# Query rows in five scratch slots, and layer two's routed results as plain loads added by GpSimd

## The chip, the cores and the metric

One core of one Trainium2 chip runs the whole program. The metric is the device time of one execution in microseconds (us); the time of a kernel is the median of its runs. A profiled execution is one run of its own, recorded by the hardware profiler.

## The reference

The program is two layers on x of 64 batches x 128 rows x 128 columns. The layer norm has no weights.

```python
x = x + xattn0(layernorm(x), side, memory=ctx)   # 16 heads of 8; keys: 128 side rows and 120 context rows
x = x + moe(layernorm(x))                        # 8 experts, the two best per token
x = x + xattn1(layernorm(x), ctx)                # 16 heads of 8; keys: 120 context rows
x = x + lora_moe(layernorm(x))                   # 8 small experts, the two best per token, gelu
```

An attention projects q, k and v, scales q by 8 ** -0.5, takes a softmax over the keys for each head, weighs v with it and projects once more. The expert layer computes `silu(a) * g @ w2` for the two chosen experts of each token and adds the two results, weighted by their gates.

## The kernel before, in words

The 64 batches are 16 groups of four (`GB = 4`, `NG = 16`). The program has four stages one after the other, with a barrier of all engines between them: attention of layer one with the routing of its tokens (`attention_layer` with `first`, and `Router`), the experts (`expert_tiles`, 135 tiles of 128 routed rows), attention of layer two (`attention_layer` again), and the small experts (`adapter_layer`). All loops over groups are unrolled.

In `attention_layer` every engine runs `step(g)` for g from -4 on. In one step an engine works on several groups at once: scores, exponents and weighted values of group g, maxima of the scores of group g+1, projections and stacks of groups g+2 and g+3, loads of groups g+3 to g+5, output projection of group g-1. The order of TensorE (PE), ScalarE (ACT) and VectorE (DVE) inside a step is written out by hand in `jobs` and `UNIT`; GpSimd (POOL) and SyncE (SP) follow the order of their own `step`.

The scores need more than bf16, so q and k are each split into three bf16 parts (`NPART = 3`). The nine products of parts are laid one under the other in the contraction: a head has 8 dimensions, and a stack has 8 x 9 rows for them with some spare rows, 122 rows in all (`q_st`, `k_st`). Rows `a, a+5, a+10, ...` of the query stack, 24 of them for each of a = 0, 1, 2, are filled by one DMA each (`load_q`, L337 to L340); the same rows of the key stack by `load_k` (L332 to L335).

[...] So the parts go through scratch in HBM: `q_parts` is written to `q_scr` by `write_q` (L327 to L330), and `load_q` reads it back. A group has two pairs of batches (`pr`). For a pair, `q_scr[p, pr, a, k]` has 3 x 3 slots: the first index is the part, the second a copy. `write_q` writes all three parts three times, once for each copy k; `load_q(a)` then reads the three equal copies of part a. That is three writes of 192 KB and three loads of 192 KB a pair.

SP's step in layer two (L347 to L396) is in this order: wait until the keys of g+2 are written and its queries are split by POOL, `write_q(0)`, `write_q(1)`, `load_k(0)`, `load_q(0)` (which waits until the first pair is written), the store of group g-1, `load_x` of g+5, `load_src` of g+4, `write_k` of g+3, `load_k(1)`, `load_q(1)`. In layer one the keys of g+2 are written first. `evac` of the job QP on ACT (L543 to L547) also waits until the queries of the group before are written, since it overwrites `q_parts`.

The two results of the experts for each token lie in `ys` in HBM. In layer two, x has to get them before its statistics. `add_routed` (L425 to L435) issues a DMA from POOL's queue for each of the two choices (`TOP = 2`): it reads 256 KB of `ys` and adds it to `x_t` in SBUF (`accum_op`). The second waits for the first. POOL's step in layer two is: split of the queries of g+2 (L412 to L418, about 3 us), `add_routed(g+4, 0)`, split of the keys of g+3, variance of g+3 (L498, L500), `add_routed(g+4, 1)`, the bias added to x of group g (L519). `statistics` on DVE (L671 to L684) waits for the second.

The maxima of each row of scores (DVE, L708) are turned by PE and sent to rows 120 and 121 of the query stack by two small DMAs of ACT's queue (`send_shifts`, L566 to L572); the scores of the group (PE, L852) wait for them. `load_src` (L281) brings the context that PE needs for the keys (L819).

Of the kernel before, what the change touches and what calls it, by code (L numbers as in the profile page):

```python
# [6 lines left out]
BF16 = mybir.dt.bfloat16  # L7
I32 = mybir.dt.int32
ACT = mybir.ActivationFunctionType
ALU = mybir.AluOpType  # L10
AX = mybir.AxisListType

B, S, D = 64, 128, 128
# [3 lines left out]
GB = 4  # L17
# [10 lines left out]
STACK_ROWS = SHIFT_ROW + 2  # L28
HALF = H // 2


# [53 lines left out]
def attention_layer(nc, x_in, x_out, side_t_in, ctx_in, ctx_t_in, layer, consts, route, stacks, ys=None, expert_w=None,  # L85
# [23 lines left out]

    q_scr = nc.dram_tensor(tag + "q_rows", (2, 2, NPART, NPART, DH, H, 2, S), BF16, kind="Internal").ap()  # L110
    k_scr = nc.dram_tensor(tag + "k_rows", (2, 2, NPART, DH, H, 2, NK), BF16, kind="Internal").ap()
# [59 lines left out]
    with ExitStack() as c:  # L171
# [43 lines left out]
        stored = two(lambda p: sem(f"stored{p}"))  # L215
        if not first:
            routed_added = [two(lambda p: sem(f"routed_added{p}{k}")) for k in range(TOP)]
        k_written = sem("k_written")
# [43 lines left out]
        def _(sp):  # L262
            def load_x(gl):
                q = gl.par
                emptied(sp, gl + -NX, "OP")
                if not first:
                    wait(sp, routed_added[0][q], gl.pair * 16)
                sp.dma_start(x_t[gl.n % NX][:], x_in[gl.n]).then_inc(x_loaded[q], 16)

            def load_ctx(gl):  # L270
# [29 lines left out]
            def step(g):  # L300
# [26 lines left out]
                def write_q(pr):  # L327
                    for k in range(NPART):
                        sp.dma_start(q_scr[p, pr, :, k].rearrange("a d h b s -> (d h) a (b s)"),
                                     q_parts[:, :, 2 * pr:2 * pr + 2].rearrange("r a b s -> r a (b s)")).then_inc(q_written[pr], 16)  # L330

# [5 lines left out]
                def load_q(pr):  # L337
                    wait_apart(sp, q_written[pr], (g2.n + 1) * 16 * NPART, passed)
                    for a in range(NPART):
                        sp.dma_start(q_st[p][a:TERM_TOP:ROW_STEP, pr].rearrange("r h b s -> r (h b s)"),  # L340
                                     q_scr[p, pr, a].rearrange("c d h b s -> (c d) (h b s)")).then_inc(st_loaded[p][pr], 16)

# [39 lines left out]
                if g_next.exists:  # L382
                    if not first and g_next.n == 1:
                        load_x(g4)
                    load_x(g_next)
                if first:
                    if g3.exists:
                        load_src(g3)
                else:
                    if g4.exists:  # L390
                        load_src(g4)
                    if g3.exists:
                        write_k(g3)
# [12 lines left out]
        def _(pool):  # L406
# [18 lines left out]
            def add_routed(g4, k):  # L425

                if not g4.exists:
                    return
                if k == 0:
                    pool.wait_ge(x_loaded[g4.par], (g4.pair + 1) * 16)  # L430
                else:
                    pool.wait_ge(routed_added[0][g4.par], (g4.pair + 1) * 16)
                rows = bass.ts(g4.n * TOP + k, S * GB)
                pool.dma_start(x_t[g4.n % NX][:], ys[rows].rearrange("(s b) d -> s b d", b=GB),
                               accum_op=ALU.add).then_inc(routed_added[k][g4.par], 16)  # L435

# [96 lines left out]
        def _(act):  # L533
            def evac(g, k, job):
# [6 lines left out]
                if name == "QP":  # L541

                    wait(act, q_split, gj.n)  # L543
                    for pr in range(2):
                        wait(act, q_written[pr], gj.n * 16 * NPART)
                    for dst in (qf[:], q_parts[:, 0]):
# [71 lines left out]
        def _(dve):  # L618
# [50 lines left out]
            def statistics(g3, part):  # L669
                if part == 0:  # L670
                    if first:  # L671
                        dve.wait_ge(x_loaded[g3.par], (g3.pair + 1) * 16)
                    else:
                        dve.wait_ge(routed_added[1][g3.par], (g3.pair + 1) * 16)
                    wait(dve, aggregated, g3.n)
# [1109 lines left out]
```

## Time and profile before

| | |
|---|---|
| runs, us | 1621.14, 1621.58, 1639.67; median 1621.58 |
| profiled execution | 1629.65 us, span 1627.9 us, mean granted clock 0.932 |
| busy, us of the span | PE 1388.4 (85%), DVE 1091.2 (67%), ACT 874.4 (54%), POOL 870.7 (53%) |
| DMA over the span | 183990 packets, 239.30 MB, mean 147 GB/s |
| SP's queue (q1) | 164608 packets, 209.51 MB, 42.8% of 16 engines' span |
| POOL's queue (q0) | 13024 packets, 25.91 MB, 6.5% |
| query rows to scratch | 192 DMAs of 192 KB, 4.0 us to landing |
| query rows to the stacks | 192 DMAs of 192 KB |
| routed results added to x | 32 DMAs of 256 KB on POOL's queue |

The profile tells for each engine the time it was busy; matmuls are pipelined, so a busy PE is not one at its peak. "Granted clock" is the share of full speed that TensorE's clock had. Behind an instruction of the timeline, in brackets, stands how long its engine sat idle before it and what ended that. Times of the timeline are in us from the start of the span. Layer one's first group reaches its maxima at about 36 us, layer two's at about 1095 us; the stretches 120 to 600 us and 1120 to 1400 us lie inside the two layers.

### The profile page before, as it was taken

The page shows a single profiled execution, that of the slowest core. Times are in us where ns is not written, and L with a number is a line of the kernel's source. Part 1 is how long each engine was busy: PE and PEld are TensorE (multiplying, and loading weights), DVE is VectorE, ACT ScalarE, POOL GpSimd, SP SyncE. Part 2 cuts the span into 40 slices and gives each one's busy share as a digit, 9 for nine tenths or more (in the row PEclk, how much of TensorE's full clock was granted, in tenths as well). Part 3 has the DMA queues.
Part 4 walks back from the last instruction along what each step waited for, and adds up shares of the span by engine and source line. Part 5 has one row for each costly group of instructions (what it writes and reads, how often), then busy time and mean ns, then how long its engine had stood idle before and what let it go on. Part 6 is the DMA issues. An engine that isn't in the chain of part 4 may idle for free. (4 is left out here: it accounts for less than half of the span.)

```text
span 1627.9 us, 46512 instructions
## 1 busy us (share of the span) xinstructions
PE 1388.4 (85%) x16805; PEld 1122.0 (69%) x16805; DVE 1091.2 (67%) x3395; ACT 874.4 (54%) x1634; POOL 870.7 (53%) x1021
## 2 busy tenths in 40 slices
PE   1789988989998988827999999827999999979998
PEld 0477766666666666617999998815777777757776
DVE  6779777777777776443644444446888888757776
ACT  1366665666656654615655555414666666634444
POOL 4447677777777764554666666624444444112221
PEclk9799999999999999858999999957999999989999
DMA  6677766665566552041222222168889988411221
GB/s 185 184 203 223 209 186 184 176 176 180 175 177 193 174 155 70 25 167 52 63 61 59 59 59 58 54 175 236 248 254 264 254 246 236 150 46 66 77 71 53
DMA packets 183990, 239.30 MB, mean 147 GB/s; under 512 B 37744, under 2 KB 147184, under 8 KB 176608
## 3 DMA queue, kind: packets, MB, share of 16 engines
q1 hardware_dynamic: 164608, 209.51, 42.8%
q0 software_dynamic: 13024, 25.91, 6.5%
q8 instruction: 131, 2.15, 0.6%
q10 hardware_dynamic: 6144, 1.06, 0.4%
q14 instruction: 83, 0.68, 0.1%
HBM read 148.34 MB, written 87.00 MB: 145 GB/s over the span
## 5 line engine op out<-in xcount | busy, mean ns | idle before, releaser
L708 DVE TENSOR_REDUCE L_neg_max<-L_ps_mx 128x2 f32<-128x496 f32 (+1 forms) x768 | 495.2, 660 | 183.9 <-PE L_ps_mx L865 142.0
L587 ACT ACTIVATE L_p<-L_ps_sc 120x512 f32<-120x512 f32 (+1 forms) x768 | 420.8, 599 | 288.1 <-PE L_ps_sc L852 255.1
L865 PE MATMUL L_ps_mx<-stack_k,stack_q 118*128 118x248 bf16 (+1 forms) x2048 | 308.7, 255 | 51.9 <-DMA stack_q<-L_q_rows 26.0
L852 PE MATMUL L_ps_sc<-stack_q,stack_k 122*120 122x128 bf16 (+1 forms) x3072 | 310.1, 225 | 24.5 <-DMA stack_q<-L_mT 12.5
L852 PEld LDWEIGHTS L_ps_sc<-stack_q,stack_k 122*120 122x120 bf16 (+1 forms) x3072 | 246.5, 125 | 92.9 <-issue 45.4
L885 PE MATMUL L_ps_o<-L_p,L_v 120*9 120x128 f32 (+1 forms) x6144 | 245.5, 284 | 20.6 <-issue 18.0
L865 PEld LDWEIGHTS L_ps_mx<-stack_k,stack_q 118*128 118x128 bf16 x2048 | 151.4, 101 | 105.7 <-DVE L_neg_max L708 41.8
L885 PEld LDWEIGHTS L_ps_o<-L_p,L_v 120*9 120x9 f32 (+1 forms) x6144 | 150.0, 93 | 75.9 <-issue 53.3
L1440 DVE TENSOR_TENSOR M_hT<-M_act_a,M_ps_g 128x384 f32<-128x384 f32 x135 | 74.8, 554 | 129.8 <-issue 76.5
L1231 POOL DMA_INDIRECT routed_in<-R_xn,R_slot x128 | 127.3, 995 | 39.5 <-issue 32.2
L1363 POOL DMA_INDIRECT routed_out<-M_y,M_x x135 | 132.2, 979 | 27.3 <-issue 21.1
L1409 ACT COPY M_w<-stack_k 128x768 f32 x135 | 112.1, 832 | 57.6 <-PE M_ps_g L1386 31.4
L1359 POOL COPY M_w<-stack_q 128x384 f32 x135 | 68.2, 505 | 96.7 <-PE M_ps_y L1395 84.9
L1414 ACT ACTIVATE M_act_a<-M_ps_a 128x384 f32<-128x384 f32 x135 | 66.3, 491 | 95.0 <-PE M_ps_a L1386 84.6
L1386 PE MATMUL M_ps_a<-M_xT,M_w 128*128 128x128 f32 x810 | 113.4, 276 | 0.0
L1386 PE MATMUL M_ps_g<-M_xT,M_w 128*128 128x128 f32 x810 | 113.2, 276 | 0.0
L412 POOL TENSOR_TENSOR L_rem<-L_kf,L_k_parts_sb 128x512 f32<-128x512 f32 (+1 forms) x30 | 36.8, 1227 | 142.5 <-ACT L_k_parts_sb L552 142.5
L1395 PE MATMUL M_ps_y<-M_w,M_hT 128*128 128x128 f32 x810 | 112.6, 275 | 0.0
L412 POOL TENSOR_TENSOR L_rem<-L_qf,L_q_parts_sb 128x512 f32<-128x512 f32 x30 | 34.9, 1162 | 137.7 <-ACT L_q_parts_sb L547 137.7
L1058 POOL TENSOR_SCALAR R_xn<-L_out,R_mv,R_rstd 128x128 f32<-128x128 f32 x120 | 94.2, 795 | 19.6 <-DMA routed_in<-R_xn,R_slot 19.0
L1386 PEld LDWEIGHTS M_ps_g<-M_xT,M_w 128*128 128x128 f32 x810 | 101.9, 193 | 0.0
L1386 PEld LDWEIGHTS M_ps_a<-M_xT,M_w 128*128 128x128 f32 x810 | 101.6, 192 | 0.0
(193 smaller groups left out, 2395.5 us busy)
## 6 DMA issues: line engine op xcount, KB each, us to landing
L_q_rows<-L_q_parts_sb SPq DMA_DIRECT2D x192, 192.0 KB, 4.0
stack_q<-L_q_rows SPq DMA_DIRECT2D x192, 192.0 KB
stack_k<-L_k_rows SPq DMA_DIRECT2D x96, 372.0 KB
stack_k<-L_k_rows SPq DMA_DIRECT2D x96, 180.0 KB
L_k_rows<-L_k_parts_sb SPq DMA_DIRECT2D x32, 372.0 KB
M_x<-routed_in SPq DMA_DIRECT2D x135, 66.0 KB
x<-L_out SPq DMA_DIRECT2D x32, 256.0 KB
L_x<-routed_out POOLq DMA_DIRECT2D x32, 256.0 KB
```

The costliest lines, as they stand in the source:

```text
L587: nc.scalar.activation(p_t[t][u % 2][:, quarter * 4 * S:(quarter + 1) * 4 * S], ps_sc[n % NSC][0:KEYS[t], :], ACT.Exp).then_inc(sc_read, 1)
L708: nc.vector.tensor_reduce(neg_max[:, b, kk * HPB:(kk + 1) * HPB], v, AX.X, ALU.max, negate=True).then_inc(max_read, 1)
L852: last = mm(ps_sc[n % NSC][0:KEYS[t], j * S:(j + 1) * S], k_st[p][:, b // 2, h, b % 2, k0:k0 + KEYS[t]], q_st[p][:, b // 2, h, b % 2], sta ...
L865: last = mm(ps_mx[i % NMX][:, j * NK:(j + 1) * NK], q_st[p][0:TERM_TOP, b // 2, h, b % 2], k_st[p][0:TERM_TOP, b // 2, h, b % 2], start=Tr ...
L885: last = mm(ps_o[r:r + DH + 1, col:col + S], v_t[t][p][:, b, h, :], p_t[t][u % 2][:, j * S:(j + 1) * S], start=(t == 0), stop=(t == NT - 1))
L1058: last = vec.tensor_scalar(self.xn[g.par][:, k, b, 0:D], self.out_t[g.par][:, b], self.mv[:, b, 0:1], self.rstd[:, b:b + 1], ALU.subtract, ...
L1231: self.nc.gpsimd.indirect_dma_start(out=self.route.xs, out_offset=bass.IndirectOffsetOnAxis(ap=self.slot[g.par][:, b, k:k + 1], axis=0), i ...
L1363: nc.gpsimd.indirect_dma_start(out=ys, out_offset=bass.IndirectOffsetOnAxis(ap=token_row, axis=0), in_=y_t[ts % NY][:], in_offset=None).th ...
L1386: last = nc.tensor.matmul(out[:, k * S:(k + 1) * S], w1[th % NW][:, half + k * 128:half + (k + 1) * 128], xT[p][:], start=True, stop=True)
L1395: last = nc.tensor.matmul(ps_y[p][:, 0:D], hT[p][:, k * S:(k + 1) * S], w2[ty % NW][:, k * D:(k + 1) * D], start=(k == 0), stop=(k == FC - 1))
L1409: nc.scalar.copy(w1[tw % NW][:], w1_all[:, bass.ds(e_w * W1, W1)]).then_inc(w1_ready, 1)
L1440: nc.vector.tensor_tensor(hT[p][:], act_a[p][:], ps_g[p][:, 0:FC * S], ALU.mult).then_inc(hT_ready, 1)
```

## The change

`q_scr` gets five slots a pair in place of nine: the parts 0, 1, 2 and then 0, 1 again. `write_q` writes all three parts to slots 0 to 2, and the first two again to slots 3 and 4: two DMAs of 192 and 128 KB. `load_q(a)` reads the slots a, a+1, a+2, so that the rows of stack a hold the parts a, a+1, a+2 (modulo 3) against the key parts 0, 1, 2. All nine products are there as before. Waits on `q_written` count two DMAs in place of three.

In layer two, `load_x` of SP now also loads both routed results of the group, 512 KB in one DMA, to a new tile `routed_t` (two of them, by the group's parity), after a wait until both results of the group two before have been added. `add_routed` on POOL becomes a `tensor_tensor` add of 128 x 512 f32 for each choice. The load of the first context in layer two (`load_src` of group 0) moves between the loads of x of group 0 and of group 1.

```diff
+Q_SLOTS = 2 * NPART - 1
+Q_WRITES = 2
...
-    q_scr = nc.dram_tensor(tag + "q_rows", (2, 2, NPART, NPART, DH, H, 2, S), BF16, kind="Internal").ap()
+    q_scr = nc.dram_tensor(tag + "q_rows", (2, 2, Q_SLOTS, DH, H, 2, S), BF16, kind="Internal").ap()
...
         if not first:
+            routed_t = two(lambda p: sb(f"routed{p}", [S, TOP, GB, D]))
+            routed_loaded = two(lambda p: sem(f"routed_loaded{p}"))
             routed_added = [two(lambda p: sem(f"routed_added{p}{k}")) for k in range(TOP)]
...
                 if not first:
-                    wait(sp, routed_added[0][q], gl.pair * 16)
+                    wait(sp, routed_added[0][q], gl.pair)
                 sp.dma_start(x_t[gl.n % NX][:], x_in[gl.n]).then_inc(x_loaded[q], 16)
+                if not first:
+                    wait(sp, routed_added[1][q], gl.pair)
+                    rows = ys[gl.n * TOP * S * GB:(gl.n + 1) * TOP * S * GB]
+                    sp.dma_start(routed_t[q][:], rows.rearrange("(k s b) d -> s k b d", k=TOP, b=GB)).then_inc(routed_loaded[q], 16)
...
                 def write_q(pr):
-                    for k in range(NPART):
-                        sp.dma_start(q_scr[p, pr, :, k].rearrange("a d h b s -> (d h) a (b s)"),
-                                     q_parts[:, :, 2 * pr:2 * pr + 2].rearrange("r a b s -> r a (b s)")).then_inc(q_written[pr], 16)
+                    for slot0, n in ((0, NPART), (NPART, Q_SLOTS - NPART)):
+                        sp.dma_start(q_scr[p, pr, slot0:slot0 + n].rearrange("a d h b s -> (d h) a (b s)"),
+                                     q_parts[:, 0:n, 2 * pr:2 * pr + 2].rearrange("r a b s -> r a (b s)")).then_inc(q_written[pr], 16)
...
-                    wait_apart(sp, q_written[pr], (g2.n + 1) * 16 * NPART, passed)
+                    wait_apart(sp, q_written[pr], (g2.n + 1) * 16 * Q_WRITES, passed)
                     for a in range(NPART):
                         sp.dma_start(q_st[p][a:TERM_TOP:ROW_STEP, pr].rearrange("r h b s -> r (h b s)"),
-                                     q_scr[p, pr, a].rearrange("c d h b s -> (c d) (h b s)")).then_inc(st_loaded[p][pr], 16)
+                                     q_scr[p, pr, a:a + NPART].rearrange("c d h b s -> (c d) (h b s)")).then_inc(st_loaded[p][pr], 16)
...
                     if not first and g_next.n == 1:
                         load_x(g4)
+                        load_src(g4)
                     load_x(g_next)
...
-                    if g4.exists:
+                    if g4.exists and g4.n > 0:
                         load_src(g4)
...
                 if k == 0:
                     pool.wait_ge(x_loaded[g4.par], (g4.pair + 1) * 16)
+                    pool.wait_ge(routed_loaded[g4.par], (g4.pair + 1) * 16)
                 else:
-                    pool.wait_ge(routed_added[0][g4.par], (g4.pair + 1) * 16)
-                rows = bass.ts(g4.n * TOP + k, S * GB)
-                pool.dma_start(x_t[g4.n % NX][:], ys[rows].rearrange("(s b) d -> s b d", b=GB),
-                               accum_op=ALU.add).then_inc(routed_added[k][g4.par], 16)
+                    pool.wait_ge(routed_added[0][g4.par], g4.pair + 1)
+                x = x_t[g4.n % NX]
+                nc.gpsimd.tensor_tensor(x[:], x[:], routed_t[g4.par][:, k], ALU.add).then_inc(routed_added[k][g4.par], 1)
...
-                        wait(act, q_written[pr], gj.n * 16 * NPART)
+                        wait(act, q_written[pr], gj.n * 16 * Q_WRITES)
...
-                        dve.wait_ge(routed_added[1][g3.par], (g3.pair + 1) * 16)
+                        dve.wait_ge(routed_added[1][g3.par], g3.pair + 1)
```

## Rows read from the trace of the kernel before

**Rows 1.** Windows: length, busy (instructions) by engine, granted clock, DMA share, GB/s
```profile
120.00:600.00 480.00, 434.19 (x6293) 334.72 (x6292) 367.49 (x1149) 296.27 (x604) 347.07 (x383) 0.94 0.62 185
1060.00:1120.00 60.00, 25.51 (x115) 14.16 (x116) 31.54 (x71) 9.18 (x15) 21.03 (x25) 0.56 0.78 202
1120.00:1400.00 280.00, 268.25 (x4164) 214.15 (x4163) 227.18 (x592) 186.52 (x359) 134.08 (x146) 0.99 0.87 247
```

**Rows 2.** Waits of PE, 1120 to 1400 us: total us, times, longest
```profile
PE L_ps_sc L852 <- DMA stack_q<-L_mT: 10.0, 16, 1.1
PE L_misc L819 <- DMA L_srcT<-in_ctx_t: 3.6, 2, 2.8
```

**Rows 3.** Waits of PE, 120 to 600 us
```profile
PE L_ps_o L885 <- issue: 17.2, 47, 1.0
```

**Rows 4.** Timeline of POOL and PE in layer one (start, us, instruction)
```profile
403.97 1.10 POOL L1231 DMA_INDIRECT routed_in<-R_xn,R_slot  x1 [0.18 <-issue]
...
432.86 1.10 POOL L1231 DMA_INDIRECT routed_in<-R_xn,R_slot  x1 [0.17 <-issue]
...
409.80 0.85 PE L1203 MATMUL L_misc<-C_wT,R_xnT 128*128 128x24 f32 x7 [0.92 <-issue]
...
438.60 0.64 PE L885 MATMUL L_ps_o<-L_p,L_v 120*9 120x128 f32 x4 [0.44 <-issue]
```

**Rows 5.** DMA queues and issues, 1120 to 1400 us
```profile
q1 hardware_dynamic: 55093, 61.79, 70.5%
q0 software_dynamic: 3456, 6.29, 14.8%
...
L_q_rows<-L_q_parts_sb SPq DMA_DIRECT2D x84, 192.0 KB, 4.0
...
stack_q<-L_mT ACTq DMA_DIRECT2D x56, 8.0 KB, 4.5
```

**Rows 6.** DMA issues, 120 to 600 us (last column: median us to landing)
```profile
stack_q<-L_mT ACTq DMA_DIRECT2D x48, 8.0 KB, 3.2
```

**Rows 7.** Timeline of SP's queue in one step of layer two
```profile
1204.46 4.66 SPq L329 DMA_DIRECT2D L_q_rows<-L_q_parts_sb  x6
...
1215.66 0.53 SPq L281 DMA_DIRECT2D L_srcT<-in_ctx_t  x1
```

**Rows 8.** Groups by form, 1120 to 1400 us: busy, mean ns, idle before
```profile
L708 DVE TENSOR_REDUCE L_neg_max<-L_ps_mx 128x4 f32<-128x480 f32 x221 | 142.5, 650 | 46.7 <-PE L_ps_mx L865 46.5
...
L434 POOL DMA_DIRECT2D L_x<-routed_out x24 | 21.7, 905 | 0.0
...
L412 POOL TENSOR_TENSOR L_rem<-L_qf,L_q_parts_sb 128x512 f32<-128x512 f32 x13 | 15.1, 1162 | 111.4 <-ACT L_q_parts_sb L547 111.4
```

**Rows 9.** Timeline, entry of layer two
```profile
1069.60 0.66 DVE L733 TENSOR_TENSOR L_k_parts_sb<-L_rem,L_k_parts_sb 128x480 bf16<-128x480 f32 x1
...
1071.87 0.87 DVE L678 BATCH_NORM_STATS2 L_stats<-L_x 128x6 f32<-128x128 f32 x4 [1.61 <-DMA L_x<-routed_out]
...
1083.21 1.55 SPq L329 DMA_DIRECT2D L_q_rows<-L_q_parts_sb  x3
...
1089.20 2.22 SPq L340 DMA_DIRECT2D stack_q<-L_q_rows  x3
...
1095.12 0.98 PE L865 MATMUL L_ps_mx<-stack_k,stack_q 118*128 118x120 bf16 x8 [1.47 <-DMA stack_q<-L_q_rows]
...
1096.89 0.69 ACT L547 ACTIVATE L_qf<-L_misc,C_bias 128x512 f32<-128x512 f32 x1 [14.19 <-DMA L_q_rows<-L_q_parts_sb]
...
1115.41 0.38 PE L865 MATMUL L_ps_mx<-stack_k,stack_q 118*128 118x120 bf16 x4 [1.85 <-DMA stack_q<-L_q_rows]
```

**Rows 10.** Timeline, entry of layer one
```profile
23.64 1.48 SPq L329 DMA_DIRECT2D L_q_rows<-L_q_parts_sb  x3
...
36.06 1.01 PE L865 MATMUL L_ps_mx<-stack_k,stack_q 118*128 118x248 bf16 x4 [15.67 <-DMA stack_q<-L_q_rows]
...
68.22 0.59 PE L865 MATMUL L_ps_mx<-stack_k,stack_q 118*128 118x248 bf16 x2 [3.46 <-DMA stack_q<-L_q_rows]
```

## The prediction

> **What bounds the kernel now.** I read the windows first, then PE's waits in each attention layer, then the DMA queues of layer two, then the timelines of the two entries.
>
> The windows [rows 1] show three different stages. Inside layer two, PE is busy for 268.25 of 280 us at a granted clock of 0.99. PE is the bound there, and 11.75 us of idle time is all that a faster supply can give back in that stretch. The DMA engines are at 0.87, next to full. Inside layer one PE is busy for 434.19 of 480 us, with the DMA engines at 0.62. In the entry of layer two (1060 to 1120 us) PE is busy for 25.51 of 60 us with DMA at 0.78: there a chain of transfers and small steps sets the time.
>
> PE's idle time inside layer two is mostly a wait for DMA [rows 2]: 10.0 us in 16 waits for the row shifts on ACT's queue, none over 1.1 us, and 3.6 us in two waits for the context. The query rows do not appear in that stretch: their loads arrive in time. PE's largest wait inside layer one is "issue", 17.2 us in 47 pieces [rows 3], so PE waits for nothing that the profile shows. These pieces come in bursts some 3 to 6 us behind the first of four scatters of POOL [rows 4]: a scatter at 432.86, a stall that ends at 438.60; a scatter at 403.97, a stall that ends at 409.80. Query writes lie beside the first of these bursts and not beside the second, so I do not count the bursts as theirs.
>
> **The change part by part.** The sums are made against the profiled execution, 1629.65 us (span 1627.9 and 1.75 us around it). It is 8.1 us (0.5%) above the median of the runs; a saving is carried over to the median in us.
>
> *DMA work in layer two.* In 1120 to 1400 us, 84 query writes of 192 KB are 16.5 MB [rows 5]. Two of 192 and 128 KB in place of three of 192 leave 5/9, so 7.3 MB go. SP's queue took 70.5% for 61.79 MB, 1.14 points a MB, so this is 8.4 points of the engines' time. The accumulating DMAs took 14.8% for 6.29 MB, 2.35 points a MB, twice as dear. As plain loads at 1.14 the same bytes take 7.2 points, so 7.6 more are saved. The DMA share should fall from 0.87 to about 0.71. SP issues four writes in place of six at 0.78 us each (4.66 / 6 [rows 7]) and one load of about 0.5 us more: 1 us a step less, which SP spends waiting.
>
> *The row shifts.* Their median landing is 4.5 us at a DMA share of 0.87 [rows 5] and 3.2 us at 0.62 in layer one [rows 6]. On the line between, 0.71 gives 3.7 us, 0.8 us sooner. The mean wait is 10.0 / 16 = 0.63 us, so most waits would go. The bounds are 0 and 10.0 us. The new 512 KB load goes out just ahead of the context's load [rows 7], close behind the shifts' issue, and keeps the engines full at that moment, so I take 6 us.
>
> *The adds on POOL.* The nearest row is POOL's 128 x 512 f32 subtraction, 1162 ns [rows 8]. Two a group replace two DMA issues of 905 ns: about 0.5 us more a group. POOL was idle for 111.4 us ahead of the query split alone, over 8 us a group, and that covers it: 0 us. Without the cover it would be 16 x 0.5 = 8 us; below 0 nothing is to be had, since nobody waits for POOL inside the layer. Behind the first add are queued POOL's key split and SP's write of the keys. The add waits for x and the routed rows. SP issues them just before the context's load at 1215.66 [rows 7]. The add follows POOL's query split, as SP's query writes do, and those come at 1204.46 and one step later; a step is 20 us (four shift DMAs a group, 56 in 280 us [rows 5]). So the loads have some 9 us to land: they have time.
>
> *SP's new wait* is for the adds of the group two before, made by POOL in the step before, some 20 us earlier; behind it are queued the context load, the key write and the second pair's stacks. It costs 0 unless POOL slips a whole step, for which its 8 us of idle time a group leave no reason.
>
> *Entry of layer two.* Four terms, along [rows 9].
> 1. The statistics of group 0 begin at 1071.87, 1.61 us after DVE was free, because the second accumulation had just landed. DVE's key split ends at 1069.60 + 0.66 = 1070.26 and stands ahead of them in DVE's order. However fast the adds, no more than 1.6 us is gained. I take 1.6.
> 2. The first query write goes out at 1083.21 and has landed at 1089.20: 6.0 us for 576 KB. 256 KB less at 202 GB/s [rows 1] is 1.3 us, and one issue less is 0.5 us: 1.8 us. Bounds 0.5 and 3.
> 3. ACT's next query copy waits for the second pair's write until 1096.89, idle for 14.19 us. It gets terms 1 and 2 and again 1.3 us: 4.7 us earlier.
> 4. The next group's maxima wait for their rows until 1115.41, behind one more write: 1.3 us more.
> That makes 6.0 us by 1115; bounds 2 and 9.
>
> *Entry of layer one.* The first maxima wait at 36.06 for rows whose write was issued at 23.64, and the second group's at 68.22 [rows 10]. Each has one write of 256 KB less ahead of it, 1.3 us. Part of the second may be lost in the work between, so of 2.6 us I take 2.0; bounds 0 and 4.
>
> *Inside layer one* the write is as much shorter, but PE does not wait for it: 0; it is a rival below. *The context* waits (3.6 us) get 512 KB of routed rows ahead of them and lose as much of query writes: 0, bounds below. The load that moves at the start of layer two has 512 KB more ahead of it, about 2.5 us at 202 GB/s if the keys wait for it; I leave that inside the bounds of the entry.
>
> Sum: 6 + 6 + 2 = 14 us. 1629.65 - 14 = 1615.7 for a profiled execution, and 1621.6 - 14 = 1607.6 for the median, 0.9% less.
>
> **The rivals.**
>
> *A: the shifts stay late.* Their wait hangs on the burst of loads that follows their issue, which the change makes longer by 512 KB. Against it speaks that the accumulation, in flight at the same time, was twice as dear a byte. Only the entries gain: 1621.6 - 8 = 1613.6.
>
> *B: the bursts inside layer one do shrink.* One of the two bursts a group lies beside the query writes. If it goes whole, most of the 17.2 us [rows 3] goes too: 1607.6 - 15 = 1592.6. Against it: the second burst has no query write beside it [rows 4].
>
> *C: slower, by the context.* In SP's queue the 512 KB of routed rows stand directly ahead of the context for PE's key projection (L819), issued at 1215.66 [rows 7]. At 247 GB/s [rows 1] they take 2.1 us. PE was late for the context twice already [rows 2], so its margin is thin. If nothing made up for it, 13 groups would pay 2.1 us: 27 us less 8 for the entries, 1640.6. It decides once the margin is under 2.1 us in most groups. Against it: 512 KB of query writes ahead in the same queue, and the accumulations, are gone.
>
> *D: slower, by DVE held up under the adds.* The 32 adds of 1.16 us are 37 us; if each held DVE for its whole length and PE behind it, the time would be 1607.6 + 37 = 1644.6. The row speaks against it: 221 reductions of DVE took 650 ns in the mean [rows 8] in a stretch in which POOL was busy for 134 of 280 us [rows 1], and DVE has 53 us of idle time there. It decides where DVE's work on two SBUF operands, or its x norm, falls under an add. The Trainium skill ("SBUF — State Buffer", section "SBUF: two separate sides") states a rule of this sort: GpSimd and VectorE share one pair of SBUF ports, and whoever takes it keeps it to the end of the instruction. It names copies, casts and scalar operations of VectorE, and those with two SBUF inputs; the reductions from PSUM, which are most of DVE's time here, showed no such hold.
>
> *E: the change does not shorten the chain.* If landing time were fixed and not by the byte, the entry would gain the issues alone: about 1 us, and with no gain for the shifts 1620.
>
> **How the numbers follow.** Forecast 0.45, A 0.24, B 0.12, C 0.08, D 0.04, E 0.07. The forecast's own range is 1600 to 1615 (bounds 2 to 9, 0 to 10, 0 to 4). The range 1590 to 1626 holds it, A, E and half of B, and leaves out some 0.18: C, D and B's far half. About 2% is what a measurement of this kernel can tell from no change, so below 1589.1 or above 1654. Faster by more: half of B and a tail of the forecast, 0.08. Slower by more: a tail of C and D, 0.03. Within: 0.89.
>
> **What would show it right or wrong.** In the profile after: 128 query writes, q1 near 201 MB, and POOL's queue 8.4 MB lighter; the DMA share inside layer two near 0.71; the shifts' median landing under 4 us there and PE's wait for them near 4 us in place of 10.0; the first maxima of layer two some 3 to 4 us earlier from the start of the layer, the next group's about 6; POOL's adds at 1.16 us; layer one's issue waits as before. Wrong would be a wait of PE for the context or of DVE under an add in every group (C, D), a shift landing still at 4.5 us (A), issue waits cut by half (B), or a saving over 28 us.

## The result, and the profile after

The changed kernel takes 1637.13 us (median of 42 runs, 1620.27 to 1651.55), the kernel before 1629.29 us (42 runs beside them, 1612.18 to 1644.54). The ratio is 1.0055, with an interval from 1.0037 to 1.0073 (it leaves out runs more than 1.5% above the fastest of their kernel, so it is not quite the quotient of the two medians): the change makes the kernel about 0.55% slower, 9 us. I had forecast 14 us faster, 1607.6 us, with a range up to 1626. The three runs of before that I was shown (1621.58) lie below the later median, but the change lies beyond the range with them too: 1.0055 x 1621.58 = 1630.5.

The profiled execution of after took 1642.66 us, its span is 1640.9 us at a mean granted clock of 0.928. That is 13.0 us longer than the span before, so it shows the loss somewhat larger than the medians do.

What the change does to the DMA work is as forecast. SP's queue moves 201.12 MB in place of 209.51, POOL's 17.51 in place of 25.91, and 64 + 64 query writes stand in place of 192. The windows of after, beside [rows 1] (length, busy by engine, granted clock, DMA share, GB/s):

```profile
120.00:600.00 480.00, 424.31 (x6076) 327.52 (x6067) 353.92 (x1109) 288.44 (x587) 334.07 (x369) 0.93 0.56 164
1060.00:1120.00 60.00, 22.90 (x99) 12.48 (x99) 34.17 (x70) 6.43 (x11) 23.94 (x25) 0.54 0.53 164
1120.00:1400.00 280.00, 258.90 (x3959) 205.32 (x3958) 217.80 (x574) 181.62 (x346) 138.28 (x144) 0.98 0.70 218
```

In layer two the DMA share fell from 0.87 to 0.70 (I had worked out 0.71), and in layer one from 0.62 to 0.56. Yet PE is busy for less of both stretches: 258.90 us in place of 268.25, and 424.31 in place of 434.19. The second window starts in other work than before, since layer two starts some 7 us later, so its busy times are not compared.

The DMA queues and issues of after in 1120 to 1400 us, beside [rows 5] (last column: median us to landing):

```profile
q1 hardware_dynamic: 43497, 59.90, 68.4%
...
L_q_rows<-L_q_parts_sb SPq DMA_DIRECT2D x26, 192.0 KB, 2.4
L_q_rows<-L_q_parts_sb SPq DMA_DIRECT2D x26, 128.0 KB, 2.3
...
stack_q<-L_mT ACTq DMA_DIRECT2D x54, 8.0 KB, 3.3
```

The query writes land in 2.4 us in place of 4.0, and the median shift in 3.3 us in place of 4.5. By the medians everything is sooner. PE's waits in the same stretch, beside [rows 2] (total us, times, longest), say otherwise:

```profile
PE L_ps_sc L861 <- DMA stack_q<-L_mT: 14.8, 11, 1.8
PE L_misc L828 <- DMA L_srcT<-in_ctx_t: 4.8, 1, 4.8
```

PE waits longer for the shifts: 14.8 us in place of 10.0, in fewer and longer waits. The context costs one wait, which ends at 1126.99, when the layer has just started. PE's waits inside layer one, 120 to 600 us, beside [rows 3]:

```profile
PE L_ps_mx L874 <- DVE L_neg_max L717: 18.3, 18, 2.7
PE L_ps_o L894 <- issue: 17.2, 42, 1.1
PE L_misc L1208 <- POOL R_xn L1067: 8.5, 6, 2.5
```

The issue waits are 17.2 us as before. The two others are what grew: the wait for DVE's maxima was 8.3 us in 15, the wait for POOL's normalized rows of the router 1.0 us in 2.

**Where the 13 us are.** PE projects the queries of each group once (L815 before, L824 after), so the starts of these matmuls in PE's timeline mark the pace, group by group; the 17th is the first of layer two.

| from, to | before, us | after, us | gain |
|---|---|---|---|
| start to 6th group (entry of layer one) | 181.47 | 173.17 | +8.3 |
| 6th to 7th group | 40.53 | 44.26 | -3.7 |
| 7th to 16th group (9 groups) | 367.69 | 379.81 | -12.1 |
| 16th group to first load of x in layer two | 469.63 | 469.40 | +0.2 |
| that load to 20th group (entry of layer two) | 77.67 | 77.43 | +0.2 |
| 20th to 31st group (11 groups) | 225.15 | 231.89 | -6.7 |

These sum to -13.8, and the rest of the program gives 0.8 back. PE's busy time tells how much of a loss is waiting and how much is PE at a lower granted clock: in the nine groups of layer one it is 332.0 us in place of 330.2 (clock 0.924 and 0.930), so 10.3 of the 12.1 us are waiting; in the eleven groups of layer two it is 217.1 in place of 214.9 (clock 0.985 and 1.00), so 2.2 of the 6.7 us are not. Three things happened: the entry of layer one gained more than forecast; all of it and more was lost in the groups of layer one that have scatters beside them; and the steady part of layer two lost where I had forecast a gain.

**Layer two.** One first pair of after, in the timeline of SP, ACT and PE (start, us, instruction, idle time before it and what ended that):

```profile
1265.41 0.46 SPq L276 DMA_DIRECT2D L_routed<-routed_out  x1
1265.91 0.47 SPq L289 DMA_DIRECT2D L_srcT<-in_ctx_t  x1
1266.47 1.43 SPq L332 DMA_DIRECT2D L_k_rows<-L_k_parts_sb  x2
1266.58 0.51 ACTq L580 DMA_DIRECT2D stack_q<-L_mT  x1
1267.13 0.79 ACTq L580 DMA_DIRECT2D stack_q<-L_mT  x1
1270.82 1.08 PE L824 MATMUL L_misc<-L_xnT,C_w 128*128 128x512 f32 x2
1273.07 0.43 PE L861 MATMUL L_ps_sc<-stack_q,stack_k 122*120 122x128 bf16 x4 [1.17 <-DMA stack_q<-L_mT]
```

The two small shifts go out on ACT's queue 1.2 us behind the 512 KB of routed rows on SP's (0.5 to 1.2 us in the eleven groups that have routed rows there). PE's scores start 5.9 us behind the second shift's issue, and PE has then waited 1.17 us. The second pair's shifts have no such load ahead of them and are not waited for: the eleven waits all stand at the first pair of a group. The median over 54 shifts hides that. Taken apart by the traces, the second shift of a first pair lands 5.5 us behind its issue before and 6.05 in after (medians), while that of a second pair, beside which before issued an accumulating DMA of 256 KB, came down from 4.0 to 2.6. In the last group with a context load, which has no routed rows ahead of it, the first pair's second shift of after lands in 3.8 us.

**Layer one.** The step of after that answers to the one at 432.86 in [rows 4], in the timeline of SP, POOL, DVE and PE:

```profile
434.25 2.97 SPq L337 DMA_DIRECT2D L_q_rows<-L_q_parts_sb  x4
434.39 1.10 POOL L1240 DMA_INDIRECT routed_in<-R_xn,R_slot  x1 [0.17 <-issue]
...
437.32 2.22 SPq L342 DMA_DIRECT2D stack_k<-L_k_rows  x3
...
444.33 3.14 POOL L1067 TENSOR_SCALAR R_xn<-L_out,R_mv,R_rstd 128x128 f32<-128x128 f32 x4 [2.41 <-DMA routed_in<-R_xn,R_slot]
447.62 0.63 PE L1208 MATMUL L_misc<-C_ident,R_xn 128*128 128x128 f32 x4 [1.21 <-POOL R_xn L1067]
453.41 1.26 DVE L717 TENSOR_REDUCE L_neg_max<-L_ps_mx 128x2 f32<-128x496 f32 x2 [4.23 <-remote]
454.14 0.39 PE L874 MATMUL L_ps_mx<-stack_k,stack_q 118*128 118x248 bf16 x2 [2.66 <-DVE L_neg_max L717]
```

The same step of before, SP and POOL:

```profile
432.72 4.85 SPq L329 DMA_DIRECT2D L_q_rows<-L_q_parts_sb  x6
...
437.68 2.23 SPq L334 DMA_DIRECT2D stack_k<-L_k_rows  x3
...
441.32 3.15 POOL L1058 TENSOR_SCALAR R_xn<-L_out,R_mv,R_rstd 128x128 f32<-128x128 f32 x4 [0.90 <-DMA routed_in<-R_xn,R_slot]
```

Two writes fewer let SP go on to the loads of the key stacks (three of 372 KB) 2.9 us behind the first scatter, where it was 4.8 us before. They now run beside the scatters. POOL, which can normalize the next rows only when the scatters have read the old ones, starts 9.9 us behind the first scatter in place of 8.5. This step is no exception: over the ten such steps between 220 and 620 us the stack loads start 3.0 us behind the first scatter and POOL's rows 10.3 us (medians), where before it was 4.5 and 8.7. PE waits 1.21 us for those rows, and 2.66 us for DVE, which sat in a stall of 4.23 us that the profile puts down to nothing it shows ("remote").

### The profile page after: what moved, and what is told of

It is laid out like the page before. It is cut to its first block and busy times, and to the rows that moved or that the text cites. A ratio compares the mean times of both kernels' runs of the same rounds, so it can differ in the third digit from the quotient of the medians.

```text
span 1640.9 us, 46480 instructions
## 1 busy us (share of the span) xinstructions
PE 1386.3 (84%) x16805; PEld 1124.4 (69%) x16805; DVE 1092.3 (67%) x3395; ACT 875.6 (53%) x1634; POOL 880.3 (54%) x1021
## 3 DMA queue, kind: packets, MB, share of 16 engines
q1 hardware_dynamic: 135168, 201.12, 40.7%
q0 software_dynamic: 8416, 17.51, 3.2%
## 5 line engine op out<-in xcount | busy, mean ns | idle before, releaser
L861 PE MATMUL L_ps_sc<-stack_q,stack_k 122*120 122x128 bf16 (+1 forms) x3072 | 310.7, 226 | 24.0 <-DMA stack_q<-L_mT 16.7
L1372 POOL DMA_INDIRECT routed_out<-M_y,M_x x135 | 132.2, 979 | 28.1 <-issue 22.8
L1067 POOL TENSOR_SCALAR R_xn<-L_out,R_mv,R_rstd 128x128 f32<-128x128 f32 x120 | 94.1, 793 | 35.7 <-DMA routed_in<-R_xn,R_slot 35.2
## 6 DMA issues: line engine op xcount, KB each, us to landing
stack_k<-L_k_rows SPq DMA_DIRECT2D x96, 372.0 KB
L_k_rows<-L_k_parts_sb SPq DMA_DIRECT2D x32, 372.0 KB
```

The lines of the kernel that those rows point to most:

```text
L861: last = mm(ps_sc[n % NSC][0:KEYS[t], j * S:(j + 1) * S], k_st[p][:, b // 2, h, b % 2, k0:k0 + KEYS[t]], q_st[p][:, b // 2, h, b % 2], sta ...
L1067: last = vec.tensor_scalar(self.xn[g.par][:, k, b, 0:D], self.out_t[g.par][:, b], self.mv[:, b, 0:1], self.rstd[:, b:b + 1], ALU.subtract, ...
L1372: nc.gpsimd.indirect_dma_start(out=ys, out_offset=bass.IndirectOffsetOnAxis(ap=token_row, axis=0), in_=y_t[ts % NY][:], in_offset=None).th ...
```

## The experiments

Two theories came out of the traces. **T1**: in layer one the shorter write lets the stack loads start beside the scatters; the groups with scatters pay for it, and the entry's gain is lost. **T2**: in layer two the routed load, issued just ahead of the first pair's shifts, makes them late; its place costs, not its size. The rivals (letters R in the expectations) are other prices of the same parts: the adds on POOL, the overlapping slots that three loads read, a layer one that pays for the shorter write with more than the entry gives.

"Period" is the mean time of a group of layer two (20th to 31st); "nine groups" are the 7th to 16th of layer one; "POOL for scatters" is the wait in the page's row of `R_xn`, and in brackets the part of it that stands ahead of the rows of the first choice: a step scatters four times for the first choice of expert and later four times for the second, and PE reads the rows of the first alone (`self.xn[g.par][:, 0, b, 0:D]` in `Router.fill`); "PE for shifts" is the wait in 1120 to 1400 us. Times are compared with the kernel before, run on the same chip.

| kernel | ratio, interval | 6th group at | nine groups | POOL for scatters (first choice) | period | PE for shifts |
|---|---|---|---|---|---|---|
| before | 1 | 181.5 | 367.7 | 19.0 (13.7) | 20.47 | 10.0 in 16 |
| the change | 1.0055, 1.0037 to 1.0073 | 173.2 | 379.8 | 35.2 (30.6) | 21.08 | 14.8 in 11 |
| the change, once more | 1.0059, 1.0024 to 1.0094 | 172.0 | 376.5 | 27.2 (22.6) | 20.48 | 12.0 in 10 |
| slots only | 1.0036, 1.0003 to 1.0069 | 173.4 | 373.8 | 27.6 (22.8) | 20.17 | 8.1 in 11 |
| routed rows only | 1.0026, 0.9984 to 1.0068 | 179.5 | 367.3 | 17.1 (12.5) | 21.26 | 15.2 in 11 |
| hold | 0.9996, 0.9961 to 1.0031 | 174.4 | 370.4 | 20.0 (0.0) | 20.94 | 14.2 in 10 |
| routed load early | 0.9984, 0.9948 to 1.0019 | 173.4 | 372.0 | 27.6 (22.9) | 19.85 | 4.4 in 6 |
| early, once more | 1.0006, 0.9967 to 1.0044 | 174.0 | 376.5 | 29.5 (24.9) | 20.12 | 5.6 in 8 |
| third write | 1.0008, 0.9971 to 1.0046 | 180.1 | 365.8 | 19.1 (13.9) | 20.63 | 11.9 in 10 |
| hold and early | 0.9846, 0.9805 to 0.9887 | 173.4 | 358.0 | 18.6 (0.0) | 19.80 | 4.5 in 7 |
| hold and early, once more | 0.9890, 0.9861 to 0.9919 | 174.7 | 374.7 | 18.8 (0.0) | 19.76 | 3.7 in 7 |
| layer one as before, layer two slots and early | 0.9923, 0.9884 to 0.9963 | 179.2 | 364.4 | 17.5 (12.3) | 19.76 | 4.2 in 6 |
| the last with hold | 0.9889, 0.9850 to 0.9929 | 175.6 | 368.6 | 29.9 (6.4) | 19.61 | 1.4 in 5 |

The repeats show how far one execution's profile carries: the same kernel's period was 21.08 and 20.48, and the nine groups of "hold and early" 358.0 and 374.7. Of these 16.7 us, 9.3 are PE's own busy time, at a granted clock of 0.952 and 0.909. A profiled execution can also lie off its kernel's median: that of "slots only" took 1620.68 us, 9.5 less than the median. So I draw on a column of profiles only where whole classes of kernels separate in it, and on the ratios for sizes.

**The two parts alone.** Slots only: the accumulating DMAs of before stay, and the tile, its load and the adds go (the first context's load is back in its old place too).

```diff
-                    rows = ys[gl.n * TOP * S * GB:(gl.n + 1) * TOP * S * GB]
-                    sp.dma_start(routed_t[q][:], rows.rearrange("(k s b) d -> s k b d", k=TOP, b=GB)).then_inc(routed_loaded[q], 16)
...
-                nc.gpsimd.tensor_tensor(x[:], x[:], routed_t[g4.par][:, k], ALU.add).then_inc(routed_added[k][g4.par], 1)
+                rows = bass.ts(g4.n * TOP + k, S * GB)
+                pool.dma_start(x_t[g4.n % NX][:], ys[rows].rearrange("(s b) d -> s b d", b=GB),
+                               accum_op=ALU.add).then_inc(routed_added[k][g4.par], 16)
```

> Only the five query slots; the routed results are accumulated by DMA as before. Theory T1 (the stack loads of layer one now start some 2 us earlier and slow the landing of POOL's scatters, so that POOL's R_xn and PE behind it wait): layer one keeps its entry gain (8 us at the sixth query projection) and loses 1 to 1.5 us in each group with scatters; POOL's wait of R_xn for the scatters is near 35 us on the page, not 19. Layer two enters sooner and its shift waits fall below 10.0 us. Total within 0.5% of before, below the whole change by some 6 us. Rival R1 (the whole change is slower because of the adds and routed loads alone): this kernel is 0.5% or more faster than before, and the wait of R_xn stays near 19 us.

Routed rows only: nine slots and three writes in both layers, as before.

```diff
-                    for slot0, n in ((0, NPART), (NPART, Q_SLOTS - NPART)):
-                        sp.dma_start(q_scr[p, pr, slot0:slot0 + n].rearrange("a d h b s -> (d h) a (b s)"),
+                    for k in range(NPART):
+                        sp.dma_start(q_scr[p, pr, :, k].rearrange("a d h b s -> (d h) a (b s)"),
```

> Only the routed results as plain loads and adds; query slots as before. T1 and T2 (in layer two the routed load stands beside the shifts of the next group's first pair and delays their landing): layer one as before (R_xn waits near 19 us for the scatters, groups with scatters 41 us apart); in layer two PE waits over 14 us for the shifts, all in the first pair; about 0.3 to 0.6% slower than before. Rival R2 (the routed part is free or a gain, and all of the loss comes from the query slots): shift waits at or below 10.0 us and a time at or below before.

PE's wait for the shifts in layer two, first slots only, then routed rows only:

```profile
PE L_ps_sc L854 <- DMA stack_q<-L_mT: 8.1, 11, 1.6
```

```profile
PE L_ps_sc L859 <- DMA stack_q<-L_mT: 15.2, 11, 2.5
```

The parts separate by layer. The slots alone shorten layer one's entry by 8 us, lengthen its nine groups by 6, and ease layer two (20.17 a group, in the profile that lies below its median; the ratio, 1.0036, shows no gain over the whole). The routed part alone leaves layer one as it was and makes layer two slower: 21.26 a group, 15.2 us of waits. Neither kernel is faster than before by the times; the second can't be told from no change.

**Moving the routed load.** It is issued behind the query writes and ahead of the first stack loads, some 7 us ahead of the first pair's shifts, from the sixth group on, with everything else of the change kept.

```diff
                         write_q(1)
+                        if (g + 5).exists:
+                            load_routed(g + 5)
...
                         load_k(0)
```

> The whole change, but in layer two the routed load is issued behind the query writes and ahead of the stack loads, out of the burst behind the shifts. T2: PE's wait for the shifts falls from 14.8 us to under 8 us, groups of layer two come from 20.9 to about 20.2 us, 6 to 10 us less than the whole change. Rival R4 (the burst of context, key write and stack loads alone delays the shifts): waits stay at 12 us or more and the time does not move.

> The whole change with the early routed load alone, beside the kernel with both repairs: T1 says that the hold is worth 8 to 14 us more, so this is 0 to 0.5% faster than before. If it is as fast as both repairs, the hold is worth nothing.

PE's wait for the shifts in the first of the two:

```profile
PE L_ps_sc L868 <- DMA stack_q<-L_mT: 4.4, 6, 1.2
```

And the window of 1120 to 1400 us of that kernel, to be laid beside those of before and after:

```profile
1120.00:1400.00 280.00, 274.18 (x4336) 221.09 (x4334) 235.80 (x614) 189.20 (x367) 136.09 (x141) 1.00 0.71 219
```

The same bytes and the same adds, in another place: 4.4 and 5.6 us of waits in place of 14.8 and 12.0, 19.85 and 20.12 us a group in place of 21.08 and 20.48. PE is busy for 274.18 us at a DMA share of 0.71, where after had 258.90 at 0.70, and the first pair's second shift lands in 5.0 us in place of 6.05. The five profiles with the load in its late place have 20.48 to 21.26 a group, all six with it early 19.61 to 20.12. By the times it is worth 0.5 to 0.7% (0.9984 and 1.0006 beside 1.0055 and 1.0059; the intervals of the first two lie apart, those of the repeats overlap). That is T2.

**Holding the stack loads in layer one.** `load_k(0)` of layer one, and with it all that SP issues behind it, waits until the step's four scatters of the first choice have landed.

```diff
+                        if (g + -3).exists:
+                            wait(sp, rt.scattered[(g + -3).par][0], ((g + -3).pair + 1) * GB * 16)
                         load_k(0)
```

> The whole change, but in layer one SP holds the first stack loads of a step until the four scatters of that step have landed. T1: R_xn's wait for the scatters falls from 35 to 19 us or less, groups with scatters come back from 42.2 to 41 us or less apart, and the time falls by 8 to 14 us against the whole change, to just below before. Rival R3 (the stack loads are slower since they read slots three times, or the scatter wait is nothing PE depends on): the wait falls and the time stays as with the whole change, or grows, as the stacks come later.

The step of this kernel that answers to the one shown above, SP and POOL:

```profile
426.71 2.85 SPq L337 DMA_DIRECT2D L_q_rows<-L_q_parts_sb  x4
426.85 1.10 POOL L1242 DMA_INDIRECT routed_in<-R_xn,R_slot  x1 [0.16 <-issue]
...
433.74 2.22 SPq L342 DMA_DIRECT2D stack_k<-L_k_rows  x3
...
434.50 3.13 POOL L1069 TENSOR_SCALAR R_xn<-L_out,R_mv,R_rstd 128x128 f32<-128x128 f32 x4
...
447.12 2.35 POOL L1069 TENSOR_SCALAR R_xn<-L_out,R_mv,R_rstd 128x128 f32<-128x128 f32 x3 [1.22 <-DMA routed_in<-R_xn,R_slot]
```

The stack loads now start 6.9 us behind the first scatter, and POOL goes on 7.7 us behind it without a wait (9.9 with one in after). POOL's wait over the program is 20.0 us, near the 19.0 of before, but it is another wait: none of it stands ahead of the first choice's rows any more, and all of it ahead of the second choice's (447.12 in the lines above), 20.0 us in place of 5.3. The kernel is 0.6% faster than the change. A later start of a load that PE needs costs less than it saves.

**Three writes again, with everything else of the change.** The added write fills slots that no load reads (the loads read slots 0 to 4 of nine); the loads still read overlapping slots.

```diff
-Q_SLOTS = 2 * NPART - 1
-Q_WRITES = 2
+Q_SLOTS = 3 * NPART
+Q_WRITES = 3
...
-                    for slot0, n in ((0, NPART), (NPART, Q_SLOTS - NPART)):
+                    for slot0, n in ((0, NPART), (NPART, NPART), (2 * NPART, NPART)):
```

> The whole change with a third, needless write of all three parts (nine slots, none of the third copy is read beyond what the loads need), so that the writes take as long as before while the loads read overlapping slots. T1 (it is the earlier start of layer one's stack loads that hurts): R_xn's wait for the scatters is back near 19 us, groups with scatters near 40.8 us apart, and the entry gain of layer one (8 us at the sixth query projection) is gone. Rival R5 (reading slots three times makes the loads, and the scatters beside them, slower): the wait stays at 28 to 35 us and the groups at 41.5 us or more. Layer two as with the whole change: about 21 us a group.

The row of `R_xn` on this kernel's page, and then on the page of after (busy, mean ns, idle before and what ended most of it):

```profile
L1067 POOL TENSOR_SCALAR R_xn<-L_out,R_mv,R_rstd 128x128 f32<-128x128 f32 x120 | 94.2, 792 | 19.8 <-DMA routed_in<-R_xn,R_slot 19.1
```

```profile
L1067 POOL TENSOR_SCALAR R_xn<-L_out,R_mv,R_rstd 128x128 f32<-128x128 f32 x120 | 94.1, 793 | 35.7 <-DMA routed_in<-R_xn,R_slot 35.2
```

Writing 512 KB more a group than needed gives the nine groups back (365.8 us) and POOL's wait too. The stack loads start 4.6 us behind the first scatter again (median). By the nine groups and the wait, then, it is not the overlapping reads and not the bytes of the write, but the time at which SP comes to the stack loads; the ratio (1.0008 beside 1.0055) points the same way, though the two intervals overlap. In the profiles, nine groups take 364.4 to 367.7 us in all four with three writes and no hold, and 372.0 to 379.8 in all five with two. The entry's gain goes with it (180.1).

**Both cures, and the cures on layer one as before.** "Hold and early" is the change with both edits above, twice. Then layer one gets its nine slots and three writes back, while layer two keeps five slots and the early load:

```diff
+    Q_WRITES = 3 if first else 2
+    Q_SLOTS = (NPART * NPART if first else 2 * NPART - 1)
```

The fourth of these kernels adds the hold to it.

> The whole change with both repairs: stack loads of layer one held behind the scatters, and the routed load of layer two ahead of the stack loads. T1 and T2 add up: layer one as with the hold alone, groups of layer two at 19.9 us; 0.6 to 0.9% faster than before. Rival R6 (the repairs fight over the same slack, or the hold did nothing): no better than the early routed load alone, 0 to 0.3% faster.

> The whole change with both repairs once more, beside the change itself: 1.3 to 1.8% faster than before if the first measurement holds, 0.6 to 0.9% if the two single gains merely add up; R_xn's wait near 19 us, layer two near 19.8 us a group.

> Layer one exactly as before (nine slots, three writes); layer two with five slots, and with the routed load ahead of the stack loads. T1 (in layer one the entry gain and the loss beside the scatters about cancel): R_xn's wait near 19 us, no entry gain in layer one, and a time within 0.3% of the kernel with five slots in both layers and the early routed load, so 0.2 to 0.6% faster than before. Rival R7 (the slots of layer one cost more than they give, as the run with the slots alone suggests): clearly faster than that kernel, 0.6% or more faster than before.

> Layer one with nine slots and three writes as before, but its stack loads held behind the scatters; layer two with five slots and the early routed load. T1 (the hold only undoes what the earlier start of the loads does): with three writes R_xn's wait was 17.5 us without the hold, so the hold moves little; groups with scatters at 40.5 us, 0.6 to 0.9% faster than before, slower than the kernel with two writes, the hold and the early load by the entry gain of some 6 us. Rival R8 (the hold is a gain of its own): groups with scatters at 39.8 us or less, and a time as good as with two writes and the hold, 1.3% or more faster than before.

> The change as it stands, on the chip of this call: about 0.5% slower than before; R_xn's wait near 30 us, layer two near 21 us a group.

With both cures the kernel is faster than before by 1.5% and, repeated on another chip, 1.1%; the two intervals overlap. It beats both kernels of this case. The single gains had let me expect 0.6 to 0.9%; why both together gave more is not shown. With three writes in layer one and no hold it is 0.9923, where the same kernel with two writes was 0.9984 and 1.0006: so five slots in layer one cost some 0.6 to 0.8% net, with the entry's gain counted (0.9923 reaches to 0.9963 and 0.9984 begins at 0.9948, so the first comparison alone does not settle it; 1.0006 begins at 0.9967). T1 had loss and gain cancel; the loss is rather the larger. With the hold, two writes (0.9846, 0.9890) are as good as three (0.9889): the price of the shorter write is gone once the loads wait for the scatters. With the routed load early, the hold is worth 1.2 and 1.4% on two writes, and on three 0.3%, which the intervals don't tell from nothing.

One expectation did not hold. In the kernel with three writes and the hold, POOL's wait for scatters rose to 29.9 us and the kernel was no slower. The column's brackets say why: 23.5 of these stand ahead of the second choice's rows, which PE does not read, and 6.4 ahead of the first choice's. That part, not the sum, separates the profiles: 22.6 to 30.6 us in the five with two writes and no hold, 12.3 to 13.9 in the four with three, 0.0 to 6.4 in the four with the hold.

## Why the prediction was wrong

**The row shifts, "so I take 6 us".** The sign was wrong. I read the wait as one of the mean DMA share, and scaled the median landing by it; the share came out as worked out (0.70) and so did the median (3.3 us, forecast under 4), and PE waited longer all the same. The shifts of the first pair meet what SP issued within the last microsecond or so, not the mean. I had named the load, put it close behind the shifts' issue, and took 4 of 10 us off for it. I had read that place from one step [rows 7]; in the trace of before the context's load goes out ahead of the first pair's first shift, or with it, in 8 of 12 groups in that stretch. In after the routed load goes out 0.5 to 1.2 us ahead of it, not behind. The runs put the term at a loss of 0.6 us a group in the profile of after and 0.0 in the repeat, and the price of the load's place at 0.4 to 1.2 us a group (20.48 and 21.08 beside 20.12 and 19.85). Rival A named the load and that the shifts stay late, with the burst behind their issue and at too small a price. The Trainium skill has a rule for it ("DMA: Bandwidth & Descriptors", section "Issuing engines are not separate DMA queues"): transfers started by the scalar, sync and GpSimd engines run on the same 16 engines and interleave, whichever engine started them. The trace agrees: 8 KB on ACT's queue landed in 6.05 us in place of 5.5 with 512 KB just ahead on SP's, and in 5.0 with them some 7 us ahead.

**"Inside layer one the write is as much shorter, but PE does not wait for it: 0."** This step failed, and it cost most: 15.8 us from the 6th to the 16th group. The sentence is true, as PE does not wait for the write. But the write also held SP's queue, and so kept the stack loads away from the scatters. I had counted the freed issue time as time that "SP spends waiting", which it does in layer two; I did not ask what SP issues next in layer one.

**Entry of layer one, 2.0 us:** the term was too small; it gained 8.3 us in the profile and 6.8 to 9.4 in the seven other profiles with two writes (with three writes 1.4 to 2.3, but 5.9 in the one that has the hold as well). I priced bytes up to the second group's maxima. The first maxima came at 35.78 us and the second group's at 66.03 (36.06 and 68.22 in [rows 10]), so about 2 us by there, as forecast; the rest came by the fourth group (108.02 in place of 115.11), as the pairs that follow gain too until PE is the bound.

**Entry of layer two, 6.0 us:** 0.2 us in the profile. The timeline of after, beside [rows 9], in which the first load of x is at 1059.32 and here at 1066.64, 7.32 us later:

```profile
1066.64 0.33 SPq L272 DMA_DIRECT2D L_x<-x  x1
1067.03 0.43 SPq L276 DMA_DIRECT2D L_routed<-routed_out  x1
1067.50 0.46 SPq L289 DMA_DIRECT2D L_srcT<-in_ctx_t  x1
...
1073.88 1.97 PE L828 MATMUL L_misc<-L_srcT,C_w 128*128 128x480 f32 x2 [13.66 <-DMA L_srcT<-in_ctx_t]
...
1078.84 0.86 DVE L687 BATCH_NORM_STATS2 L_stats<-L_x 128x6 f32<-128x128 f32 x4
...
1093.04 0.91 SPq L337 DMA_DIRECT2D L_q_rows<-L_q_parts_sb  x2
1095.60 2.21 SPq L348 DMA_DIRECT2D stack_q<-L_q_rows  x3
...
1103.61 0.69 ACT L556 ACTIVATE L_qf<-L_misc,C_bias 128x512 f32<-128x512 f32 x1 [10.95 <-PE L_misc L824]
```

The statistics no longer wait for x and follow DVE's key split at once, as term 1 said. The first write has landed 2.6 us behind its issue in place of 6.0, a gain of 3.4 where term 2 had 1.8. ACT's copy waits for PE, no longer for the write. But the key split itself is late: the keys were projected 7.24 us behind the first load, where it was 4.80, with 512 KB of routed rows ahead of the first context. In the ten other profiles with the routed load it is 5.45 to 5.90, and with the slots alone 4.54, so this profile shows the step larger than most. I had left it inside the bounds of the entry at about 2.5 us; it belonged in the sum. The first maxima, forecast 3 to 4 us earlier from the first load, came 0.9 us later here (36.72 in place of 35.79), 0.4 earlier in the ten others, and 2.0 earlier with the slots alone. To the 20th group the slots alone gained 1.7 us (75.93), the routed part alone nothing (77.78).

**What held.** The DMA accounting; the adds on POOL at no cost (the kernels that gain have them as well; an add took 1.27 us, forecast 1.16); SP's new wait, once and for 1.0 us; no wait for the context in the steady groups. Of the rivals, A is right that the shifts stay late. B fell: the issue waits are 17.2 us in both profiles. C had the right side and the right load, but the load's price fell on the shifts, and PE waited for the context once in 1120 to 1400 us. D fell: DVE's reductions in that stretch take 650 ns as in [rows 8]. E fell: the writes land in 2.4 us.

**What stays open.** That the place of SP's stack loads in layer one costs time is shown by the hold: it moves them and what SP issues behind them, and it makes the kernel faster in three pairs whose intervals lie apart (0.9996 beside 1.0055, 0.9846 beside 0.9984, 0.9890 beside 1.0006). How it reaches PE is settled in part only. Between the 7th and the 16th group all of PE's waits sum to 35.1 us before, 46.4 after, an increase of 11.3 for 12.1 us lost; 8.3 of it is the wait for DVE's maxima and 5.0 that for POOL's rows, with smaller terms against it. The wait for POOL's rows follows the collision: there it is 1.1 to 6.0 us with two writes and no hold, 0.2 to 2.1 with three, and 0 with the hold. The wait for DVE's maxima does not: it is 16.4 us with the third write and 16.0 with the hold, beside 7.4 before and 15.7 in after. DVE's own waits of the kind "remote" rose from 39.4 to 53.2 us there, but with the third write they are 51.4 without a loss, so I do not name them as the cause. Nor do the profiles always place the hold's gain in layer one: in the second profile of "hold and early" the nine groups take 374.7 us.

## What to carry to other kernels

An instruction that nobody waits for can still be the spacing that keeps two bursts apart: before shortening one, look at what its queue issues next and at what that will then run beside. A small transfer on the critical path can be delayed by what other queues issued just before it, so where a large load is placed can decide more than its bytes or the mean share of the DMA engines. A wait summed over a row can mix instructions that the critical engine reads with others that it does not: take such a sum apart before pricing it. Look at waits by place, too: the shifts' median landing improved by 1.2 us while that of the pair in each group that PE waits for got worse.

## What the runs showed of the hardware that I had not expected

Less DMA work did not by itself help the stage that PE bounds: at a DMA share of 0.70 in place of 0.87, PE was busy for 258.90 us of 280 in place of 268.25; with the same bytes in another place, at 0.71, it was 274.18. An 8 KB transfer took 5.9 us to land behind 512 KB from another engine's queue, in the group shown. The rows that POOL's indirect DMAs read come free later the closer behind the first of them SP's 372 KB loads start: medians of 10.3 us with loads 3.0 us behind, 8.7 with 4.5, and 7.65 with 6.9 (the hold). And DVE stands still for up to 4.4 us at a time at these scatters, in waits for which the profile shows no releaser. All of them that last over 2 us in the nine groups, 11 before and 16 in after, end 5.75 to 6.11 us behind the first of four scatters. On the maxima they come to 33.3 us in 8 waits in after and 19.3 in 6 before; with the third write, which loses nothing, it is 33.2 in 9, so they are no measure of the loss.
